# A GNN, attention and expert block on one core: seven expert tiles kept on chip in place of eighteen stored ones, and work moved between engines

### Which function is being tuned?

```python
xn = layernorm(x)
# graph part
nb  = segment_sum(edge_weight[:, None] * xn[src], dst)
g   = leaky(xn @ W1.T + b1 + (nb + nb * xn) @ W2.T + b2, 0.2)
g   = g / max(norm(g), 1e-12)
# linear attention over all nodes, 8 heads of 32
q, k, v = split(xn @ Wqkv)
mix = layernorm_gamma((softmax(q) * 32**-0.5) @ (softmax_over_nodes(k).T @ v) @ Wout)
x   = x + g + mix
# experts: two of eight per node
xt  = layernorm(x)
w, idx = top2(softmax(xt @ Wr + br))
y_e = gelu((layernorm(xt) * ln_g[e] + ln_b[e]) @ fW1[e] + fb1[e]) @ fW2[e] + fb2[e]
out = x + sum over the two experts of w * y_e
```

### Which lines change?

- Tiles 0 to 6 (NKEPT = 7) stay in SBUF buffers that earlier stages no longer use; the table in HBM, its stores and the reads from it are gone. The scatter-adds inside the loop now cover tiles 7 to 34.
- The second bias of an expert is added by TensorE as one more product per half tile, with a selector and a bfloat16 split of the biases; TensorE reads the tile's expert number into a register first. VectorE's step that scaled and biased the tile (`tile_y`) is gone, and ScalarE takes the gated rows from PSUM.
- ScalarE scales the rows for the slots and makes the high half of each expert tile's input; both were on VectorE. The second layer norm's statistics are derived from the first's.
- The one-hot width W falls from 64 to 40.
- TensorE transposes an expert tile's rows behind the next node's rows instead of ahead of them.

```diff
-W = 64
+W = 40
-NSTORE = 18
+NKEPT = 7
-         ("tile", 4), ("tile", 5), ("slots", 48)] + [("tile", j) for j in range(6, NSTORE)])
+        ("tile", 4), ("tile", 5), ("slots", 48), ("tile", 6))
...
 # SyncE
-            sp.dma_start(b2b[:, h, :], ffn_b2...partition_broadcast(P)).then_inc(s_b2[h], 16)
-        def y_store(j, b): ...
-        def y_back(j): ...
...
 # GpSimd
-        with pool.Fori(CTX_IT + 3, TLAG + NSTORE) as i:
+        with pool.Fori(CTX_IT + 3, TLAG + NKEPT) as i:
             gathers(i, 0, lambda: scatters(i - (CTX_IT + 3)))
             gathers(i, 1)
-        with pool.Fori(0, (EIT - TLAG - NSTORE) // 2) as k:
+        with pool.Fori(0, (EIT - TLAG - NKEPT) // 2) as k:
             for b in range(2):
-                i = 2 * k + TLAG + NSTORE + b
+                i = 2 * k + TLAG + NKEPT + b
                 gathers(i, 0, lambda: scatters(i - (CTX_IT + 3)))
-                tile_out(i - TLAG, yg[b], tokn[b], i - TLAG - NSTORE)
+                tile_out(i - TLAG, yg[b], tokn[b], i - TLAG - NKEPT)
                 gathers(i, 1)
-        i = EIT - 1
-        gathers(i, 0, lambda: scatters(i - (CTX_IT + 3)))
-        tile_late(i - TLAG)
-        gathers(i, 1)
...
 # ScalarE
             for a in range(2):
-                last = act.activation(dst_[:, a, :], y[:, a, :], ACT.Copy,
+                last = act.activation(dst_[:, a, :], bank[:, a * D:(a + 1) * D], ACT.Copy,
                                       scale=gates[...])
+        def split_high(j, hi, bank, seen):
+            act.wait_ge(s_T, j + 2)
+            act.wait_ge(s_H, seen)
+            act.activation(hi.rearrange("p c n -> p (c n)"), bank[:, :], ACT.Copy).then_inc(s_xh, 1)
...
+            act.activation(row[0:rows, 0:D], x2n[0:rows, :], ACT.Copy, scale=rs[0:rows, 3:4]).then_inc(s_row, 1)
...
 # VectorE
-            ch.did(dve.bn_stats(bn[r, 2, :], x2n[r, :]))
-            dve.bn_aggr(mv[r, 2, :], bn[r, 2, :]).then_inc(s_v, 1)
+            dve.scalar_tensor_tensor(out=mv[r, 2, 1:2], in0=mv[r, 1, 1:2], scalar=rs[r, 2:3], in1=rs[r, 2:3],
+                                     op0=ALU.mult, op1=ALU.mult).then_inc(s_v, 1)
-            ch.did(dve.tensor_scalar(row[r, 0:D], x2n[r, :], mv[r, 2, 0:1], rs[r, 3:4], op0=ALU.subtract, op1=ALU.mult))
-            dve.tensor_copy(hi, bank[:, :]).then_inc(s_xh, 1)
-        def tile_y(j, h, loads, bank): ...
...
 # TensorE
+            if c == HC - 1:
+                pe.wait_ge(s_lnc, 2)
+                e = pe.value_load(seli[0:1, bass.ds(j, 1), 1:2]..., min_val=0, max_val=NEXP - 1)
+                for a in range(2):
+                    last = mm(bank[:, a * D:(a + 1) * D], b2sel[0:64 + NEXP, bass.ds(e, 1), :]...,
+                              b2hml[0:64 + NEXP, :], False, a == 1, skip_group_check=True)
...
-            if j is not None:
-                tile_T(j)
             if m is not None:
                 x2_transposed(m)
             node_in(n)
+            if j is not None:
+                tile_T(j)
```

More of the change, by code:

```diff
@@ L55 @@
 TLAG = CTX_IT + SEL0 + 5
-NSTORE = 18
+NKEPT = 7
 ADD0 = 48
-TAIL = ([("slots", 45), ("tile", 0), ("tile", 1), ("tile", 35), ("slots", 46), ("tile", 2), ("tile", 3), ("tile", 36), ("slots", 47),
-         ("tile", 4), ("tile", 5), ("slots", 48)] + [("tile", j) for j in range(6, NSTORE)])
+TAIL = (("slots", 45), ("tile", 0), ("tile", 1), ("tile", 35), ("slots", 46), ("tile", 2), ("tile", 3), ("tile", 36), ("slots", 47),
+        ("tile", 4), ("tile", 5), ("slots", 48), ("tile", 6))
 def program(nc, x, src, dst, edge_weight, gnn_W1, gnn_b1, gnn_W2, gnn_b2, Wqkv, Wout, gamma,
@@ L66, in program @@
     slots = nc.dram_tensor("slots", (NEXP * CAP + 2 * P, ROW), F32, kind="Internal").ap()
-    ytab = nc.dram_tensor("y_table", ((NSTORE + 1) * 2 * P, D), F32, kind="Internal").ap()
     wtab1 = nc.dram_tensor("w1_table", (NEXP * P, 2 * W1N), F16, kind="Internal").ap()
@@ L70, in program @@
     with ExitStack() as part:
-        whole(nc, part, xn_table, xn16_table, slots, ytab, wtab1, wtab2, x, src, dst, edge_weight, gnn_W1, gnn_b1,
+        whole(nc, part, xn_table, xn16_table, slots, wtab1, wtab2, x, src, dst, edge_weight, gnn_W1, gnn_b1,
               gnn_W2, gnn_b2, Wqkv, Wout, gamma, Wr, br, ln_g, ln_b, ffn_W1, ffn_b1, ffn_W2, ffn_b2, out)
@@ L89, in __call__, with whole @@
         self.settle()
-def whole(nc, part, xn_table, xn16_table, slots, ytab, wtab1, wtab2, x, src, dst, edge_weight, gnn_W1, gnn_b1,
+def whole(nc, part, xn_table, xn16_table, slots, wtab1, wtab2, x, src, dst, edge_weight, gnn_W1, gnn_b1,
           gnn_W2, gnn_b2, Wqkv, Wout, gamma, Wr, br, ln_g, ln_b, ffn_W1, ffn_b1, ffn_W2, ffn_b2, out):
@@ L229, in whole @@
     xl = cut(9488, KC * P, F16).rearrange("p (c n) -> p c n", c=KC)
-    b2b = cut(9744, 2 * D).rearrange("p (h d) -> p h d", h=2)
-    y = cut(10256, 2 * D).rearrange("p (a d) -> p a d", a=2)
+    b2sel = cut(9744, NEXP * P // 2, BF16).rearrange("p (e n) -> p e n", e=NEXP)
+    b2hml = cut(10256, D // 2, BF16)
+    b2raw = cut(10384, D)
+    b2left = cut(10768, D)
+    b2hi = cut(11024, D // 2, BF16)
     yg = [xin[:, 2 * b:2 * b + 2, :].rearrange("p b d -> p (b d)").bitcast(F32).rearrange("p (a d) -> p a d", a=2) for b in range(2)]
@@ L262, in whole @@
     late += [cut(6144, 2048)[:, k * 2 * D:(k + 1) * 2 * D].rearrange("p (a d) -> p a d", a=2) for k in range(4)]
[L263 to L267, removed]
+    late += [xin[:, 0:2, :].rearrange("p b d -> p (b d)").bitcast(F32).rearrange("p (a d) -> p a d", a=2)]
+    late += [acc_flat[:, 9216 + k * 2 * D:9216 + (k + 1) * 2 * D].rearrange("p (a d) -> p a d", a=2) for k in range(2)]
+    assert len(late) == NLATE
+    kept = [view.rearrange("p (a d) -> p a d", a=2)
             for view in (wkv[:, 0, :, :].rearrange("p c n -> p (c n)").bitcast(F32),
@@ L271, in whole @@
                          xT[:, :, :, :, :].rearrange("p h a c n -> p (h a c n)").bitcast(F32),
-                         v[:, :, :, :].rearrange("p h c n -> p (h c n)")[:, 0:2 * D], srcT[:, 0:2 * D])]
-    back += [acc_flat[:, 9216 + k * 2 * D:9216 + (k + 1) * 2 * D].rearrange("p (a d) -> p a d", a=2) for k in range(6)]
-    NBACK = len(back)
+                         v[:, :, :, :].rearrange("p h c n -> p (h c n)")[:, 0:2 * D], wqkv[:, 0, D:3 * D], wqkv[:, 1, D:3 * D])]
+    assert len(kept) == NKEPT
     psE = [banks[0], banks[1]]
@@ L377, in whole @@
     s_wt1, s_wt2 = ([sem(f"s_{n}{h}") for h in range(2)] for n in ("tile_w1", "tile_w2"))
-    s_xe, s_b2 = ([sem(f"s_{n}{h}") for h in range(2)] for n in ("tile_rows", "tile_b2"))
-    s_add, s_ys = sem("s_added"), sem("s_ystored")
+    s_xe = [sem(f"s_tile_rows{h}") for h in range(2)]
+    s_rs, s_row, s_b2 = sem("s_rs"), sem("s_row"), sem("s_b2")
+    s_add = sem("s_added")
     s_bases = sem("s_bases")
-    s_yb = s_x + s_cl + s_tab[1:2]
-    YB0 = [16] * 7 + [16 * -(-(NT - b) // XB) for b in range(XB)] + [32 * 4]
-    assert len(s_yb) == len(YB0) == NBACK
     s_Yh = sem("s_tile_Yhalf")
     s_T, s_xh, s_xl, s_H, s_gelu, s_hh, s_hl = (sem(f"s_tile_{n}") for n in ("T", "xh", "xl", "H", "gelu", "hh", "hl"))
-    s_Y, s_y1, s_yg, s_gt, s_gc = (sem(f"s_tile_{n}") for n in ("Y", "y1", "yg", "gates", "gc"))
+    s_Y, s_yg, s_gt, s_gc = (sem(f"s_tile_{n}") for n in ("Y", "yg", "gates", "gc"))
     s_list, s_pads, s_lc = sem("s_list"), sem("s_pads"), sem("s_lc")
-    out_order = list(range(NSTORE, EIT - TLAG)) + [t for what, t in TAIL if what == "tile"] + list(range(NKEEP, PAIRS))
+    out_order = list(range(NKEPT, EIT - TLAG)) + [t for what, t in TAIL if what == "tile"] + list(range(NKEEP, PAIRS))
     order = {j: at for at, j in enumerate(out_order)}
@@ L439, in _ @@
         expert_load(0)
-        for k in range(2):
-            sp.dma_start(ytab[(2 * NSTORE + k) * P:(2 * NSTORE + k + 1) * P, :], zeros[:, 0:D]).then_inc(s_ys, 16)
         sp.dma_start(out[N:N + P, :], zeros[:, 0:D]).then_inc(s_out, 16)
@@ L487, in tile_w2 @@
             sp.dma_start(wb[h][:, 2 * W1N:2 * W1N + 2 * W2N], wtab2[bass.ds(e * P, P), :]).then_inc(s_wt2[h], 16)
[L488 to L493, removed]
         def tile_rows(s, h=0):
@@ L509, in tile_rows @@
             sp.dma_start(xe[:, h, :, :], slots[bass.ds(r, 2 * P), :].rearrange("(a p) d -> p a d", p=P)).then_inc(s_xe[h], 16)
[L511 to L526, removed]
         def expert_store(e):
@@ L535, in expert_store, with node @@
                 expert_load(e + 1)
-        def node(n, s=None, j=None, e=None, store=None):
+        def node(n, s=None, j=None, e=None):
             last = isinstance(n, int) and n == FULL
@@ L550, in node @@
                 tile_w2(j)
-            if store is not None:
-                y_store(j - 1, store)
             if e is not None:
@@ L563, in _ @@
         sp.dma_start(b1raw, ffn_b1).then_inc(s_w, 16)
+        for k in range(3):
+            sp.dma_start(b2raw[32 * k:32 * k + NEXP, :], ffn_b2).then_inc(s_b2, 16)
         xn_load(0)
@@ L572, in _ @@
         node(SEL0 + 1, s=1, j=0)
[L573 to L577, removed]
```

(159 more changed lines are left out.)

### What did one profiled run look like?

One profiled execution on the slowest core, in us unless ns is written; L12 is line 12 of the kernel. 1 busy time (PEld: TensorE's weight loads), 2 busy tenths in 40 slices (PEclk: granted clock), 3 DMA queues, 4 the chain that ended last, 5 costly groups with the idle time before them and its releaser, 6 DMA issues. The chain is left out here.

```text
span 1879.5 us, 43537 instructions
## 1 busy us (share of the span) xinstructions
PE 1451.6 (77%) x13365; PEld 1208.8 (64%) x13365; DVE 1243.9 (66%) x4093; ACT 811.0 (43%) x1713; POOL 1162.0 (62%) x1080
## 2 busy tenths in 40 slices
PE   2349968777788889988999889978988866899600
PEld 1226746666677778777777767767777655789600
DVE  6965556777788777788778777877777654444200
ACT  1424413334355455545555545544544443556300
POOL 1436677777777677767777777777777533223344
PEclk9869976666788888888888888888878878999855
DMA  6554437778667666667666676766667566988533
GB/s 214 203 171 146 140 106 258 249 253 282 200 199 228 223 210 207 206 214 225 214 205 209 199 218 191 210 194 201 204 188 217 164 158 181 292 252 256 136 42 36
DMA packets 177999, 371.24 MB, mean 198 GB/s; under 512 B 26288, under 2 KB 129386, under 8 KB 161558
## 3 DMA queue, kind: packets, MB, share of 16 engines
q1 hardware_dynamic: 112852, 230.51, 37.7%
q0 software_dynamic: 61344, 137.20, 27.4%
q10 hardware_dynamic: 3746, 2.83, 0.5%
HBM read 299.14 MB, written 71.30 MB: 197 GB/s over the span
## 5 line engine op out<-in xcount | busy, mean ns | idle before, releaser
L687 POOL DMA_INDIRECT got<-xn_table,idx x832 | 845.6, 1016 | 348.2 <-issue 237.0
L1587 PE MATMUL bank<-arena,stage 128*128 128x256 f16 x1968 | 289.8, 306 | 0.1
L1587 PE MATMUL bank<-hot,got 128*128 128x64 f16 x4992 | 193.8, 199 | 88.4 <-DMA got<-xn_table,idx 82.0
L1587 PEld LDWEIGHTS bank<-arena,stage 128*128 128x128 f16 x1968 | 219.9, 113 | 60.5 <-issue 11.0
L1587 PEld LDWEIGHTS bank<-hot,got 128*128 128x128 f16 x4992 | 180.1, 102 | 107.7 <-DMA got<-xn_table,idx 92.8
L1587 PE MATMUL bank<-stage,arena 128*128 128x256 f16 x1968 | 223.2, 274 | 8.0 <-DMA stage<-w_table 8.0
L1587 PEld LDWEIGHTS bank<-stage,arena 128*128 128x128 f16 x1968 | 190.7, 98 | 30.8 <-issue 8.2
L859 ACT ACTIVATE arena<-bank,dabT 128x256 f32<-128x256 f32 x328 | 133.9, 472 | 57.3 <-PE bank L1587 56.5
L1186 DVE TENSOR_TENSOR hot<-mask,wT 128x512 f16<-128x512 f16 x210 | 144.4, 692 | 1.0
L698 POOL DMA_INDIRECT slots<-row,slot x98 | 103.1, 1052 | 32.1 <-issue 29.6
L924 ACT ACTIVATE sd<-mv,eps 128x1 f32<-128x1 f32 (+1 forms) x147 | 42.5, 289 | 185.3 <-DVE mv L1313 145.6
(11 more groups left out here) (293 smaller groups left out, 2976.4 us busy)
## 6 DMA issues: line engine op xcount, KB each, us to landing
stage<-w_table SPq DMA_DIRECT2D x96, 1024.0 KB, 6.8
stage<-in_L_ffn_W_dram SPq DMA_DIRECT2D x16, 1024.0 KB, 11.6
w_table<-arena SPq DMA_DIRECT2D x16, 1024.0 KB
arena<-w_table SPq DMA_DIRECT2D x16, 1024.0 KB, 6.2
arena<-slots SPq DMA_DIRECT2D x56, 260.0 KB, 3.5
got<-xn_table,idx POOLq DMA_INDIRECT x832
arena<-in_L_ffn_b_dram SPq DMA_DIRECT2D x56, 128.0 KB, 6.1
acc<-in_x_dram SPq DMA_DIRECT2D x6, 1024.0 KB, 16.1
```

The source lines that it names most:

```text
L687: pool.indirect_dma_start(out=got[h][:, k, :], out_offset=None, in_=xn16_table[:, :], in_offset=bass.IndirectOffsetOnAxis(ap=idx[h][:, k:k ...
L1587: return pe.matmul(o, lhsT, rhs, start=start, stop=stop, **kw)
```

### What were the times without the change?

| what | value |
| --- | --- |
| time, median of 3 runs | 1875.21 us (1873.47 to 1880.05) |
| profiled execution, its own time | 1881.28 us |
| its span | 1879.5 us |
| PE busy | 1451.6 us, 77% |
| VectorE (DVE) busy | 1243.9 us, 66% |
| GpSimd (POOL) busy | 1162.0 us, 62% |
| ScalarE (ACT) busy | 811.0 us, 43% |
| PE busy, 600 to 900 us | 271.42 of 300 us |
| PE busy, 1780 to 1880 us | 0.00 of 100 us |

### Faster or slower?

The kernel now needs 5.3% less time.

| what | before | after |
| --- | --- | --- |
| time, median | 1877.63 us (1873.47 to 1886.27, 4 runs) | 1780.04 us (1774.07 to 1785.1, 4 runs) |
| span of the profiled execution | 1879.5 us | 1772.3 us |
| end of PE's last product | 1770.8 us | 1758.2 us |
| from there to the end of the span | 108.7 us | 14.1 us |

The ratio is 0.9473, 95% interval 0.9427 to 0.9519: 97.6 us less by the medians. The profiled execution after is the fastest of its four (1774.07 us), so the two traces differ by more than the medians, 107.2 us.

What follows compares the result with a forecast made beforehand. The prediction took two limits: the scatter-adds running alone behind PE's last product, and the node loop's turn, held by GpSimd (POOL). It summed 1875 - 113 - 25 + 26 - 7 + 7 = 1763 us, range 1735 to 1798 us.

Steps and rivals of the forecast that it cites:

- The end, 113 us off: Behind PE's last product, about 123 us of scatter-adds shrink to about 10 us, as eleven tiles leave the tail.
- Turns without scatter-adds fall to GpSimd's 23.6 us, 25 us off over nineteen turns: Node loop: about nineteen turns of 25 us each shorten by 1.3 us to GpSimd's own work.
- the prediction's sum of sixteen gathers and two scatters: GpSimd's work in a node turn: gathers of 1.016 plus 0.28 us, scatters of 1.046 plus 0.30, together 23.4 us.
- Turns with scatter-adds are bound by GpSimd at 27.4 us: Node loop: two scatter-adds cost GpSimd about 4 us more a turn, whatever VectorE and PE save.
- Eleven more of them, 26 us on: Node loop: eleven more turns take scatter-adds and grow from 25 to 27.4 us.
- Between the loop and the last tiles, 7 us off and 7 on: After the node loop: 7 us off without HBM reads competing with weight loads, 7 on for PE's late-tile work.
- PE's register read and two bias products in each late tile, 7 us on: Last fifteen tiles on PE: the register read and two bias products add 7 us.
- the stall of PE's queue by this read: Loop: stall and router's wait for delayed scatters cost 4 us in each of 41 turns; chance of any slowdown over 0.3%: 0.03.

### Why the time came out at 1780 us

**The main cause.** The gain is the line of scatter-adds behind PE's end. It took 108.7 us before and 14.1 us after. With only the seven tiles kept in SBUF, and everything else as before, the kernel took 1791.75 us instead of 1880.03, 88 of the 98 to 100 us that the whole change gains. With the moved work alone (bias on PE, row scaling and high halves on ScalarE, later transposes; the one-hots still 64 wide, the tiles still stored) it took 1885.92 us: no gain. Put on top of the kept tiles, the moved work changed nothing measurable either (1793.0 against 1791.75 us). The narrower one-hots on top of both gave some 13 us, from 1793.0 to 1780.04.

A page of the Trainium skill bears on how this line is read. Perfetto Trace Analysis, section DMA Instruction — SWDGE (GPSIMD), says that the profiled end of such a DMA is the end of descriptor generation, not of the data's move. The trace agrees: GpSimd shows 1.55 us for a scatter-add, and the next tile starts only when the landing, 3.76 us in the chain after, is over. In the busy digits of GpSimd (3 or 4 tenths at the end before) this line looks more than half idle; in the chain of waits it is solid.

**Two delays made the line so long before.** The prediction named the second only in passing. GpSimd had eleven more tiles to add behind the loop. Beside PE's late tiles one took 11.1 us (twelve from 1612.77 to 1745.87 us), at the quiet end 6.6 us. It takes them in order, so one tile that is not yet back from HBM stops all. Its waits before, first from 1456 to 1560 us, where the last nodes' rows stand behind these tiles in its queue, and then from 1558 to 1760 us:

```profile
POOL out_dram L716 <- DMA wkv<-y_table: 19.4, 1, 19.4
```

```profile
POOL out_dram L716 <- DMA out_dram<-acc,dabT: 47.5, 6, 9.4
POOL out_dram L716 <- DMA acc<-y_table: 34.8, 1, 34.8
```

Two waits for reads back, 19.4 and 34.8 us, lie in it. So when PE ended at 1770.8 us, GpSimd had only begun the fourth of the nineteen late tiles; the other fifteen, 6.6 us each, and the last landing make up the 108.7 us. No run separates the eleven tiles from the waits for their reads. After, GpSimd kept pace with PE: for each of the eleven late tiles from 1621 to 1733 us it waited 7.7 to 7.8 us for ScalarE's gated rows.

**The prediction, term by term.** It said 1763 us; measured were 1780.04, inside its range of 1735 to 1798.

- *The end, 113 us off:* the mechanism was right, the size was not, and this is the largest miss. The traces give 108.7 - 14.1 = 94.6 us. The prediction took the point where the chain of waits leaves PE, 1755 us, for PE's end, but PE worked on until 1770.8 us. What the chain shows last on an engine is not the engine's last work; the timeline shows that. And the chain's step from PE to GpSimd at that point was no real dependence: the scatter-add there read the rows of a tile that ScalarE had finished some 190 us earlier, and what it waited for was the landing before it.
- *Turns without scatter-adds fall to GpSimd's 23.6 us, 25 us off over nineteen turns:* this step failed. (Its rows add up to 23.4 us, not 23.6.) The first eight turns did not fall at all (26.6 us before, 27.0 after): they wait for the experts' weights from HBM, 28.5 us on PE from 260 to 480 us after and 19.9 before, and the chain of waits after is theirs there (start, length, what):

```profile
315.01 15.17 DMA stage<-in_L_ffn_W_dram
330.32 6.99 PE bank L1562 x32
341.94 15.10 DMA stage<-in_L_ffn_W_dram
```

  From node 9 to 19 the turn fell from 25.7 to 25.0 us only. Up to node 19 the kernel gained 9.4 us: 5.4 lie ahead of the loop, 2.7 of them are lost again by node 9, and 6.8 come from node 9 to 19. The time that PE no longer waits for the tile step of VectorE came back as a wait for gathered rows. PE's waits from 505 to 750 us before, and those of PE, GpSimd and VectorE after:

```profile
PE bank L1831 <- DVE arena L1430: 9.2, 6, 2.5
PE bank L1587 <- DMA got<-xn_table,idx: 9.0, 13, 1.8
```

```profile
PE bank L1562 <- DMA got<-xn_table,idx: 21.1, 17, 3.7
...
POOL got L648 <- DVE idx L1150: 17.6, 8, 4.9
...
DVE idx L1150 <- PE bank L1562: 12.9, 4, 4.6
```

  The three lines after read as a ring: PE waits for gathered rows, GpSimd for the indices of the next gathers, and VectorE, which writes them once the buffer is free, for PE. In such a ring the sum of GpSimd's work is a floor and not the turn's time. The kernel without the loop's scatter-adds shows it again: 25.6 us a turn, with 23.4 us of work on GpSimd by the prediction's sum of sixteen gathers and two scatters. The ring is a reading of these waits; which of its links would shorten the turn was not tried.
- *Turns with scatter-adds are bound by GpSimd at 27.4 us:* this step holds. The turns measure 27.2 us from node 20 to 30 and 27.3 from 31 to 45, and from 1075 to 1415 us GpSimd waited 0.3 us for indices beside its own issue; with these scatter-adds left out the turns took 25.5 to 25.6 us and that wait 34.8 us. *Eleven more of them, 26 us on:* 11.3 us. The turns they replace took 26.0 us, not 25; the prediction had counted scatters in a stretch, which is coarse.
- *Between the loop and the last tiles, 7 us off and 7 on:* 13.8 us off. No row of the trace before gave either 7. The reads back cost more than bandwidth. They held up GpSimd's queue, the last nodes' rows behind it, and with them PE: PE's longest wait for an expert tile's rows there was 13.1 us before. From node 45 to 48 the time fell from 89.4 to 73.4 us; with the kept tiles alone it was 73.5, and with the moved work alone and the tiles stored 87.6.
- *PE's register read and two bias products in each late tile, 7 us on:* a late tile takes 11.14 us instead of 10.91, 3.4 us over fifteen. The products are 10.70 us for 98 after and 10.48 for 96 before, 109 ns each in both: the read shows no gap. In the loop, the moved work on top of the kept tiles left the turn from node 20 to 30 at 27.5 us, against 27.7. So the stall of PE's queue by this read, which the prediction named as the way to a slower time (about 1900 us; its 4 us in each of 41 turns, put on 1763, would be 1927), did not come.

The sum in the traces is -94.6 - 9.4 + 11.3 - 0.7 - 13.8 = -107.2 us, beside -112 predicted: errors of 14 to 18 us in four terms nearly cancelled, so that the forecast lies this close is luck in part. The rest of the 17 us between prediction and median lies in which execution was traced: 1881.28 us before, 6.1 over the median that the prediction starts from, and 1774.07 us after, 6.0 under the median.

Left open: why the moved work alone makes the turns longer when the stores are there (26.3 us from node 9 to 19, against 25.7 before). PE waits for gathered rows in that kernel too, but no run isolates which of the moved steps does it. How the 13 us of the one-hot width split between VectorE and PE was not tried either.

### What carries over to other kernels?

Look first at what runs alone behind the busiest engine's last instruction: a line of dependent DMAs costs its landings, whatever the busy shares say, and moving links of it under the busy stretch can pay many times its price (here 11.3 us in the turns that took them, for 94.6 us at the end). Before summing one engine's work to a new bound, check whether the engines wait for each other in a ring; then a saving on one of them turns into a wait on the next. And an in-order queue that waits for one transfer holds up everything behind it, so a read back can cost time in a stage that does not use its data.

### What did the runs show of the hardware?

- A scatter-add of 128 rows takes GpSimd 1.55 us at the quiet end of the run and lands about 3.8 us after its start; GpSimd then waits 3.0 to 3.3 us for the landing before it goes on. Before, from 1558 to 1760 us, while PE's late tiles loaded their weights beside it, the waits for such landings averaged 47.5 / 6 = 7.9 us in one buffer and reached 9.4 us. What lengthened them was not tried.
- A register read on PE between two bursts of products showed no gap: 109 ns a product with it and without it.
- The one-hot product of VectorE, 320 elements a partition instead of 512, takes 492 instead of about 692 ns, so 0.71 of the time for 0.63 of the elements. With the mask (72.4 to 50.5 us) and the sums (59.7 to 49.7 us) VectorE saved 74 us by the narrower one-hots, and the time moved by some 13 us.
